# Routers with column tiles, expert-weight tables transposed by VectorE, and one joint routing of two batches

**Trace summary.** How to read it: one execution, slowest core, us unless ns; L and a number is a source line. 1 busy time by engine, 2 the same in 40 slices (tenths; PEclk the granted TensorE clock), 3 DMA queues, 4 the chain that set the end, 5 groups by cost and what they waited for, 6 DMA issues and landing times.

```text
span 168.5 us, 3024 instructions
## 1 busy us (share of the span) xinstructions
PE 163.0 (97%) x834; PEld 131.7 (78%) x834; DVE 141.4 (84%) x394; ACT 132.7 (79%) x247; POOL 48.1 (29%) x59
## 2 busy tenths in 40 slices
PE   7899999999999999999999999999999999999992
PEld 5756588989999878888888876888888888888860
DVE  1869875967997999997799999899999898989842
ACT  3337877899699889998598689889878889888842
POOL 3344246856998030000491000192000000000000
PEclk9999999999999999999999999999999999999998
DMA  6990000000000690000590010086010067010001
GB/s 161 361 425 12 4 0 0 2 4 0 0 0 6 188 305 11 0 0 10 192 288 20 4 58 0 11 256 239 2 64 0 10 250 245 0 64 4 0 0 62
DMA packets 7040, 13.72 MB, mean 81 GB/s; under 512 B 952, under 2 KB 1872, under 8 KB 6768
## 3 DMA queue, kind: packets, MB, share of 16 engines
q1 hardware_dynamic: 6880, 13.34, 22.9%
q10 hardware_dynamic: 144, 0.20, 0.6%
HBM read 12.42 MB, written 1.11 MB: 80 GB/s over the span
## 4 chain that ended last, share of the span: by engine, by line
PE 77%; DVE 12%; issue 3%; ACT 2%; POOL 2%; DMA 2%; DVEq 0%; ACTq 0%
PE bank L971 20%; PE bank L973 20%; PE bank L972 20%; PE bank L1065 4%; PE bank L1027 3%; PE bank L1039 2%; DVE stats L621 2%; DVE nmax L675 2%; DMA x_sb<-x 2%; DVE x_sb L688 1%; PE bank L1004 1%; PE bank L988 1%; DVE t_lo L915 1%; PE bank L1051 1%; DVE bank L732 1%
## 5 line engine op out<-in xcount | busy, mean ns | idle before, releaser
L575 ACT ACTIVATE p_sb<-bank,late_sb 128x512 f32<-128x512 f32 x72 | 49.3, 684 | 6.3 <-PE bank L973 5.5
L587 ACT ACTIVATE t_hi<-pt_sb 128x512 fp32r<-128x512 f32 x64 | 40.3, 630 | 6.8 <-DVE pt_sb L907 6.1
L915 DVE TENSOR_TENSOR t_lo<-pt_sb,t_hi 128x512 fp32r<-128x512 f32 x64 | 43.8, 684 | 1.5 <-ACT t_hi L587 1.3
L971 PE MATMUL bank<-t_hi,w_hi 128*128 128x512 f32 x72 | 29.4, 409 | 0.2 <-DVE t_lo L915 0.2
L971 PE MATMUL bank<-h_hi,w_hi 128*128 128x512 f32 x72 | 28.9, 402 | 0.0
L973 PE MATMUL bank<-h_hi,w_lo 128*128 128x512 f32 x72 | 28.5, 396 | 0.0
L972 PE MATMUL bank<-t_lo,w_hi 128*128 128x512 f32 x72 | 28.5, 396 | 0.0
L973 PE MATMUL bank<-t_hi,w_lo 128*128 128x512 f32 x72 | 28.5, 396 | 0.0
L972 PE MATMUL bank<-h_lo,w_hi 128*128 128x512 f32 x72 | 28.5, 396 | 0.0
L406 POOL TENSOR_TENSOR ex<-euler,le 128x32 f32<-128x32 f32 x2 | 12.8, 6420 | 39.7 <-DVE le L721 39.7
L907 DVE TENSOR_TENSOR pt_sb<-p_sb,wb_even 128x512 f32<-128x512 f32 x32 | 21.9, 684 | 1.7 <-ACT p_sb L575 1.7
(11 more groups left out here) (132 smaller groups left out, 247.7 us busy)
## 6 DMA issues: line engine op xcount, KB each, us to landing
wb_even<-wt_dram SPq DMA_DIRECT2D x16, 256.0 KB, 5.3
w_sb<-wt_dram SPq DMA_DIRECT2D x16, 256.0 KB, 5.0
w_sb<-w SPq DMA_DIRECT2D x2, 1152.0 KB, 8.0
x_sb<-x SPq DMA_DIRECT2D x3, 256.0 KB, 4.5
out<-x_sb SPq DMA_DIRECT2D x3, 256.0 KB, 2.0
x_sb<-x SPq DMA_DIRECT2D x2, 128.0 KB, 3.0
out<-x_sb SPq DMA_DIRECT2D x2, 128.0 KB, 1.8
late_sb<-late SPq DMA_DIRECT2D x1, 205.5 KB, 3.1
```

The source lines that it names most:

```text
L575: act.activation(act_sb[:, K % SL], hid_ps[K % AHEAD][:], ACT.Gelu, bias=b1[:, k // HC, k % HC:k % HC + 1]).then_inc(gelu_ready, 1)
L587: act.activation(t_hi[:, K % SL], src[:, K % SL], ACT.Copy).then_inc(t_hi_ready, 1)
L915: dve.tensor_tensor(t_lo[:, K % SL], src[:, K % SL], full(t_hi[:, K % SL]), ALU.subtract).then_inc(t_lo_ready, 1)
L971: pe.matmul(ps, lhs[0], rhs[0], start=start, stop=False)
```

**Timings so far.**

- time, median of 3 runs: 170.41 us (170.29 to 170.67)
- profiled execution: 170.46 us, span 168.5 us
- TensorE matmul busy (PE): 163.0 us, 97%
- TensorE weight load (PEld): 131.7 us, 78%
- VectorE (DVE): 141.4 us, 84%
- ScalarE (ACT): 132.7 us, 79%
- GpSimd (POOL): 48.1 us, 29%
- granted TensorE clock: 0.997 of full speed
- chain that ended last: PE 77%, DVE 12%, issue 3%

**Reference program.**

```python
mod = (silu(c) @ wmod).reshape(4, 6, 1, -1)           # sa, ca, ga, sb, cb, gb; |ga|, |gb| >= 0.25
h = layernorm(x) * (1 + ca) + sa
x = x + ga * attention(h, Wq, Wk, Wv)
h = layernorm(x) * (1 + cb) + sb
probs = softmax(h @ router_w + router_b)               # 8 experts
topk_probs, topk_idx = top_k(probs, 2)
weights = zeros.at[token, topk_idx].add(topk_probs)
shared = gelu(h @ sw1 + sb1) @ sw2 + sb2               # 128 -> 256 -> 128
h1 = gelu(einsum('td,edh->teh', h, rw1) + rb1)         # each of the 8 experts
mixed = einsum('ted,te->td', einsum('teh,ehd->ted', h1, rw2) + rb2, weights)
x = x + gb * (shared + mixed)
```

**Patch.**

- The router has the router's weights, padded from 8 to 32 columns, as the stationary factor and the tokens as the moving one. The four tiles of tokens go to four groups of 32 partitions. VectorE transposes the resulting 128x128 block in pieces of 32x32, so that tokens are on partitions again.
- The table of weights is kept in groups of 32 columns, in three kinds (whole, high part, low part). VectorE transposes it; the transposes on TensorE, the row copy on ScalarE and the copy on VectorE fall away. All three kinds go through DRAM: the parts come back as three loads of 8 rows each.
- Batches 2 and 3 are routed together, on 64 columns instead of 32, from chunk 20 on.
- The last two batches' inputs are made earlier: batch 3's h2 at chunk 8 instead of 26, its last normalisation from chunk 4 instead of 20, the logits at chunks 10 and 12 instead of 14 and 31. The rest of batch 1's routing takes two steps a chunk instead of one.
- The matmul of the experts' bias comes at a batch's chunk 8 instead of 3.

```diff
+    G = 32
+    WHOLE, HI, LO = range(3)
-    H2_LATE = ((B - 2, 0), (B - 1, 26))
-    LOGITS_LATE = ((B - 2, 14), (B - 1, 31))
+    H2_LATE = ((B - 2, 0), (B - 1, 8))
+    LOGITS_LATE = ((B - 2, 10), (B - 1, 12))
-    ROUTE_ATTENTION = (6, 6, 6)
+    ROUTE_ATTENTION = (6, 6, 7)
-    NORM2_LAST = 20
+    NORM2_LAST = 4
-    ROUTE_AT = (0, 3, 2)
-    WT_AT = (12, 12, 11)
+    ROUTE_LAST = 20
+    GROUPS = ((0,), (1,), (2, 3))
+    BIAS_AT = 8
...
+            def load_split(b):
+                for kind in (HI, LO):
+                    sp.dma_start(wt_dram[b, kind].rearrange("g (t n) -> t g n", t=T), wst_t[:, place(b), kind]).then_inc(wt_split_stored, 16)
+                sp.wait_ge(wt_t_zeroed, 1)
+                sp.wait_ge(wt_split_stored, 32 * (b + 1))
+                if b >= 2:
+                    sp.wait_ge(accumulated, (b - 1) * NK)
+                for q, kind in ((0, HI), (32, LO), (64, HI)):
+                    sp.dma_start(full(wt_t[q:q + E, b % 2]), wt_dram[b, kind, 0:E]).then_inc(wt_t_in[b % 2], 16)
+
             def spread_weights(b):
-                sp.wait_ge(wt_rows_ready, b + 1)
-                sp.dma_start(wt_dram[b], wt_rows[WHOLE:WHOLE + E, b % 2]).then_inc(wt_stored, 16)
+                sp.wait_ge(wst_turned, group_of(b) + 1)
+                sp.dma_start(wt_dram[b, WHOLE].rearrange("g (t n) -> t g n", t=T), wst_t[:, place(b), WHOLE]).then_inc(wt_stored, 16)
+                if b:
+                    load_split(b)
                 sp.wait_ge(wt_stored, 16 * (b + 1))
...
+                if b == 0 and e == NE - 1:
+                    load_split(b)
...
+            pool.memset(full(wt_t[:]), 0.0).then_inc(wt_t_zeroed, 1)
+            pool.memset(wst[:, 1], 0.0).then_inc(wst_zeroed, 1)
...
-            def weight_rows(b):
-                act.wait_ge(wst_transposed, b + 1)
-                act.activation(wt_rows[WHOLE:, b % 2], a_ps[WHOLE:WHOLE + E, :], ACT.Copy).then_inc(wt_rows_ready, 1)
...
-                dve.tensor_tensor(lg[:, b], q_ps[:, b * T * E:(b + 1) * T * E].rearrange("p (t e) -> p t e", t=T),
-                                  rb_sb[:, None, :].to_broadcast([P, T, E]), ALU.add).then_inc(logits_ready, 1)
+                dve.transpose(lgt[:].rearrange("p t g -> p (t g)"), q_ps[:, 0:T * G]).then_inc(logits_turned, 1)
+                dve.wait_ge(logits_turned, b + 1)
+                dve.tensor_tensor(lg[:, b], lgt[:, :, 0:E], rb_sb[:, None, :].to_broadcast([P, T, E]), ALU.add).then_inc(logits_ready, 1)
...
-                dve.tensor_copy(wst[:, :, 64:64 + E].bitcast(F32R), wt)
...
+                dve.wait_ge(route_steps_done, count[0])
+                dve.wait_ge(wst_ready, g + 1)
+                if g:
+                    dve.wait_ge(wt_stored, 16 * g)
+                    dve.wait_ge(wt_split_stored, 32 * g)
+                dve.transpose(wst_t[:, 0:len(bs)].rearrange("p m k n -> p (m k n)"),
+                              wst[:, 0:len(bs)].rearrange("p m k t g -> p (m k t g)")).then_inc(wst_turned, 1)
...
-            def weights_t(b):
-                dve.wait_ge(wt_rows_ready, b + 1)
-                dve.tensor_copy(wt_t[:, b % 2], a_ps[0:KW, :]).then_inc(wt_t_ready, 1)
...
-                    if u == U - 1:
-                        route_on(ROUTE_ATTENTION[2])
+                    if u == U - 1:
+                        route_on(ROUTE_ATTENTION[1])
...
-                if u == U - 2:
-                    route_on(ROUTE_ATTENTION[1])
+                if u == U - 1:
+                    route_on(ROUTE_ATTENTION[2])
...
-                if b + 1 < B:
-                    if b and k == ROUTE_AT[b]:
-                        route = router_steps(b + 1)
-                    if b == 0 or k >= ROUTE_AT[b]:
-                        next(route, None)
+                if K == ROUTE_LAST:
+                    route = router_steps(2)
+                next(route, None)
                 if K > 1:
                     split_lo(K)
                 for late, when in LOGITS_LATE:
                     if K == when + 1:
                         router_logits(late)
-                if b + 1 < B:
-                    if b and k >= ROUTE_AT[b]:
-                        next(route, None)
-                    if k == WT_AT[b] + 3:
-                        weights_t(b + 1)
+                next(route, None)
                 if NORM2_LAST <= K < NORM2_LAST + T:
                     norm2(B - 1, K - NORM2_LAST)
...
                 for t in range(T):
-                    i = pe.matmul(q_ps[:, (b * T + t) * E:(b * T + t + 1) * E], h2[:, b % 2, t * P:(t + 1) * P], router_w, start=True, stop=True)
+                    i = pe.matmul(q_ps[t * G:(t + 1) * G, 0:T * G], router_w, h2[:, b % 2, t * P:(t + 1) * P], start=True, stop=True)
...
-            def w_transposes(b):
-                for t in range(T):
-                    i = pe.transpose(a_ps[0:WHOLE + E, t * P:(t + 1) * P], wst[:, t], ident[:])
-                i.then_inc(wst_transposed, 1)
...
-                if b + 1 < B and k == WT_AT[b]:
-                    w_transposes(b + 1)
...
-                if k == 3:
+                if k == BIAS_AT:
                     expert_bias(b)
```

More of the change, by code:

```diff
@@ L45, in adaln_attention_moe @@
     KW = 64 + E
-    WHOLE = 96
+    G = 32
+    WHOLE, HI, LO = range(3)
     PLAIN = 2
-    H2_LATE = ((B - 2, 0), (B - 1, 26))
-    LOGITS_LATE = ((B - 2, 14), (B - 1, 31))
+    H2_LATE = ((B - 2, 0), (B - 1, 8))
+    LOGITS_LATE = ((B - 2, 10), (B - 1, 12))
     VALUES_AT = {(1, 0): 0, (3, 0): 1, (HB * 2, HT - 1): 2, (U - 2, 0): 3}
-    ROUTE_ATTENTION = (6, 6, 6)
+    ROUTE_ATTENTION = (6, 6, 7)
     ROUTE_PASSAGE = (2, 4)
     WEIGHTS_LO = ((), (), (0,), (1,), (2,), (3, 4), (5, 6), ())
-    NORM2_LAST = 20
+    NORM2_LAST = 4
     H2_LO_LATE = ((B - 2, 19), (B - 1, 35))
@@ L80, in adaln_attention_moe @@
         wv = late_sb[:, o:o + D]; o += D
-        router_w = late_sb[:, o:o + E]; o += E
+        router_w = late_sb[:, o:o + G]; o += G
         b1 = late_sb[:, o:o + NK].rearrange("p (e c) -> p e c", c=HC); o += NK
@@ L144, in adaln_attention_moe @@
         ex = sb("ex", [P, B, T, E])
[L145 to L150, removed]
+        es = sb("es", [P, 2 * T])[:]
+        top = sb("top", [P, 2 * T])[:]
+        first_of = sb("first_of", [P, 2 * T])[:]
+        chosen_first = sb("chosen_first", [P, 2 * T, E])[:]
+        lgt = sb("lgt", [P, T, G])
+        wst = sb("wst", [P, 2, 3, T, G])
+        flat_wst = wst[:].rearrange("p m k t g -> p (m k t g)")
+        wst_t = sb("wst_t", [P, 2, 3, P])
         wt_t = sb("wt_t", [KW, 2, S], F32R)
-        wt_rows = sb("wt_rows", [WHOLE + E, 2, S])
         wb_even = sb("wb_even", [P, E, S])
         wb = (wb_even, w_sb[:, 0:E * S].rearrange("p (e s) -> p e s", e=E))
-        wt_dram = nc.dram_tensor("wt_dram", [B, E, S], F32).ap()
+        wt_dram = nc.dram_tensor("wt_dram", [B, 3, G, S], F32).ap()
         h2 = sb("h2", [P, 2, S])
@@ L177, in in_q_bank @@
         def in_q_bank(n, width, count):
-            o = (B + n) * T * E
+            o = T * G + n * 2 * T * E
             t = q_ps[:, o:o + count * width]
             return t.rearrange("p (n w) -> p n w", n=count)
[L183 to L189, removed]
+        pr = in_q_bank(0, E, 2 * T)
+        pr_left = in_q_bank(1, E, 2 * T)
+        is_top = in_q_bank(2, E, 2 * T)
+        chosen = (chosen_first, in_q_bank(3, E, 2 * T))
+        wt = in_q_bank(4, E, 2 * T)
+        er = in_q_bank(5, 2 * T, 1)[:, 0]
+        lmax = in_q_bank(5, T, 2 + B)[:, 2:]
         early_in = sem("early_in")
@@ L263, in adaln_attention_moe @@
         wst_ready = sem("wst_ready")
-        wst_transposed = sem("wst_transposed")
-        wt_rows_ready = sem("wt_rows_ready")
-        wt_t_ready = sem("wt_t_ready")
+        logits_turned = sem("logits_turned")
+        wt_t_zeroed = sem("wt_t_zeroed")
+        wst_zeroed = sem("wst_zeroed")
+        wst_turned = sem("wst_turned")
+        wt_split_stored = sem("wt_split_stored")
+        wt_t_in = [sem(f"wt_t_in{i}") for i in range(2)]
         hidden_ready = sem("hidden_ready")
@@ L297, in q_count, with group_of, place @@
             return b + 1 + (n if b == 0 else 1)
+        def group_of(b):
+            return [b in g for g in GROUPS].index(True)
+        def place(b):
+            return GROUPS[group_of(b)].index(b)
         def weighed(K):
@@ L335, in spread_weights @@
                         sp.wait_ge(weighed_ready, (b - 1) * (NK - HC) - (NE - 1 - e) * HC)
-                    sp.dma_start(wb[b % 2][:, e - 1], wt_dram[b, e - 1:e].to_broadcast([P, S])).then_inc(wb_in[e], 16)
+                    sp.dma_start(wb[b % 2][:, e - 1], wt_dram[b, WHOLE, e - 1:e].to_broadcast([P, S])).then_inc(wb_in[e], 16)
+                if b == 0 and e == NE - 1:
+                    load_split(b)
             def store(b):
@@ L361, in _ @@
             pool.memset(flat_wst[:, 0:P], 0.0).then_inc(filler_ready, 1)
-            pool.memset(flat_wst[:, P:], 0.0).then_inc(filler_ready, 1)
```

(95 more changed lines are left out.)

**Estimate beforehand.** From the stage of experts on, TensorE was taken to set the end. Work saved (-2.1 us), TensorE idle (+1.5 us) and a later start (+0.2 us) gave -0.4 us, so 170.0 us, between 168.3 and 171.8.

**After the run.** Slower: a run takes 0.52% more time than it did.

| | before | after |
|---|---|---|
| time, median | 170.39 us (6 runs) | 171.13 us (6 runs, 170.92 to 171.56) |
| ratio to before | | 1.0052 (95% interval 1.0034 to 1.0069) |
| profiled execution | 170.46 us, span 168.5 us | 171.56 us, span 169.6 us |
| matmul busy (PE) | 163.0 us | 161.8 us |
| VectorE busy | 141.4 us | 142.2 us |

The kernel is slower by 0.5%. It was forecast faster, at 170.0 us. TensorE is busy 1.2 us less, and the span is 1.1 us longer.

What follows compares the result with a forecast made beforehand.

Steps and rivals of the forecast that it cites:

- TensorE saves 2.1 us: Experts' stage: three weight transposes leaving TensorE save 1.3 us, two late routers at an estimated 0.5 us each save 0.8 us.
- TensorE starved in the first chunks, 1.5 us: Early chunks of the experts: VectorE falls behind by some 1.1 us, ScalarE adds about 0.4; TensorE idles 1.5 us.
- ScalarE's split of batch 3: At chunk 10 of the experts: a split on ScalarE adds about 0.4 us to TensorE's idle time.
- A later start, 0.2 us: Before the experts: VectorE loses a 0.6 us copy, gains two logit transposes, one table transpose, later routing end; costs 0.2 us.
- the end of routing comes later: Before the experts, where VectorE carries the chain: routing ends later, counted within the 0.2 us against the change.
- Later VectorE gets lighter: Later in the experts' stage: one routing and the copies of 0.68 us fall away from VectorE; no term in the sum.
- nobody waits for the tables: Tables of batches 2 and 3 are ready earlier than before, so the longer way through DRAM delays nobody; no size given.

**Why the prediction was wrong.**

The forecast was 170.0 us, 0.4 us faster, as the sum of -2.1 us (work taken off TensorE), +1.5 us (TensorE standing in the first chunks) and +0.2 us (a later start of the experts). 171.13 us was measured against 170.39. In the traces, with all times counted from VectorE's first row maximum of the attention scores, the last chunk starts 0.55 us later than before.

The main cause: the change took about 2.0 us of work off TensorE and laid work on VectorE, which feeds TensorE, in just those stretches where VectorE had little or nothing in hand. Chunk 2 starts 0.64 us later, TensorE then stands about 1.4 us in chunks 2 to 16, and 0.8 us in chunks 28 to 30, at the transpose of the joint table. With the transposes of the table cut from 384 columns a batch to 128, all other work kept (the experts' bias is then wrong), the last chunk started 0.98 us earlier, 0.43 us ahead of the kernel before; with the four last normalisations moved back by three chunks as well, 1.40 us earlier and 0.85 us ahead of before. The medians of these two, 0.1% and 0.2% below the kernel before, point the same way, but their intervals include no difference.

Step by step:

- **TensorE saves 2.1 us: right, 2.0 us.** Three groups of transposes at 0.44 us went. A late router with column tiles costs about 0.55 us, its mark on the matmuls before and behind it included (chunks 9 and 10 take 1.85 and 1.50 us, against 1.407 each for the bare matmuls), where it cost 0.89; the estimate was 0.5. The saving shows where VectorE keeps up: from chunk 30 to the last the changed kernel takes 56.37 us instead of 57.80.
- **TensorE starved in the first chunks, 1.5 us: right in size.** Chunks 2 to 16 take 22.93 us, 14 x 1.407 = 19.70 us of which are the bare matmuls (1.407 us is the distance of two chunks where nothing lies between). Transposes, two routers and the bias are about 1.8 us of the rest, which leaves 1.4 us of standing; the kernel before has next to none there. The mechanism was told too simply. With the normalisations alone moved into these chunks of the kernel before, the last chunk came only 0.08 us later: a lead takes up one burst. Two routing steps a chunk (with them VectorE needs 1.40 us a chunk, all that TensorE gives it), four normalisations, the transpose of a table (a slot of 0.49 us at chunk 7) and the bias matmul that no longer gives VectorE 0.235 us at chunk 3 are together more than that lead. The 0.4 us that the forecast laid to ScalarE's split of batch 3 wasn't seen: TensorE doesn't stand in chunks 8 to 12, where it falls.
- **A later start, 0.2 us: wrong, 0.64 us at chunk 2.** VectorE's work was put too low. The first transpose of logits and the step that waits for it put off the row maximum behind them by 0.6 us; a second one and the table's transpose, a slot of 0.5 us, follow, against one copy of 0.6 us that went. A part is swallowed, as VectorE's wait for ScalarE's exponentials shrinks from 0.92 to 0.22 us. VectorE's product of chunk 2 starts 0.41 us later for this, and a second, dependent step of routing right behind it adds 0.23 us. That the end of routing comes later, which the forecast named as well, doesn't matter: with the steps back at their former places the last chunk started at the same time to 0.01 us.
- **"Later VectorE gets lighter", and nobody waits for the tables: the step that failed most.** The sum had no term for it. One routing less is lighter on average, but the joint one is denser: at 128x64 its steps take slots of 0.13 us instead of 0.10, two a chunk, so that VectorE needs 1.47 us a chunk against TensorE's 1.41 and its lead melts. The end is a transpose of 768 columns, a single slot of 0.90 us. VectorE is busy 12.00 of the 12 us from 100 to 112 us, and TensorE waits for the low part behind that transpose. Chunks 28 to 30 take 0.40 us longer than before, with some 0.4 us less work for TensorE: TensorE stands 0.8 us in them. In the kernel before it stood 0.3 us in chunks 27 to 29, so 0.5 us is new. The thinner transposes win 0.47 us of it.

With the measured terms the sum comes out: -2.0 + 1.4 + 0.64 + 0.5 = +0.5 us. Two terms made the miss, the start (0.44 us too low) and the joint routing with its transpose (0.5 us, put at nothing). Along the chunks, after less before: +0.64 (to chunk 2) + 1.62 (2 to 16, 0.2 us of it work of TensorE that was moved there) - 0.68 (16 to 28) + 0.40 (28 to 30) - 1.43 (30 to the last) = +0.55 us. The rest of the 0.74 us between the medians can't be told apart from the start of an execution, which moves by up to 0.9 us between traces.

What stays open: with thinner transposes and later normalisations together TensorE still stands about 0.5 us in chunks 2 to 16. How much of that the second routing step a chunk has by itself wasn't tried. Nor was a transpose of the joint table in two halves, some chunks apart, or one routing step a chunk in the joint routing; so the share of the denser steps in the loss at chunk 29 is argued from the slots and not shown by a run.

**What to carry to other kernels.**

Moving work from the engine that sets the end to its feeder pays only where the feeder has time in hand at that chunk; its average load doesn't tell. Set the slots of each chunk against the time that the leading engine takes for it, carry the lead along from chunk to chunk, and do so for every stretch that the change touches, the one that looks lighter too. A single long operation in a feeder is worse than its share of the sum: it has to fit into the lead at that moment.

**What the runs showed of the hardware.**

- VectorE's transposes are paid by columns: slots of about 0.24, 0.49 and 0.90 us for 128, 384 and 768 columns, about 1 ns for each further column (0.90 - 0.24 = 0.66 us over 640 columns) beside a fixed part of some 0.1 us. The Trainium skill's "Vector Engine (DVE) Microarchitecture Reference", section 3.8, has the 32x32 array sustain one element per cycle per lane. A cost that grows in proportion to the columns, as in these slots, agrees with that.
- The matmuls of a router of 32 columns go to four groups of partitions, and its 8 take 0.36 us, 0.045 us each; eight full 128x128 ones take 0.9 us here (1.8 us for 16 in the chain of the kernel before). Within a group of four the starts lie about 0.01 us apart, while each lasts 0.30 us. The change of form costs beside that: the full matmuls right before and behind take some 0.1 us more each. The Trainium skill's "TensorEngine Tiling (Array Packing)", Key Properties, says that different tiles can load weights and multiply in parallel; the trace agrees.
- How fast TensorE starts varies from execution to execution. In the eight traces, none to three of the first four 128x512 matmuls of attention scores take 1.05 us or more instead of the later 0.59, and start 0.85 us apart instead of 0.43. In the run with the normalisations moved in the kernel before, the granted clock reads 0.50 (1.2 GHz) from 9 to 10.6 us, where its two long matmuls are, and 1.00 from 11 us on. The rows of the other traces with such matmuls read 1.00 there, but the first clock record in the trace is a rise, at 10.44 us before and at 12.41 us after, just where the long ones end; so they fit the lower clock too. This and the landing of x move all that follows by up to 0.9 us. The Trainium skill's "TensorE: Matmul & The Clock Gate", Part 1, says that the number of slow matmuls at a start varies from run to run; the traces agree.
